# Reordering TensorE, ScalarE and VectorE inside a step of the merged message stage of a four-layer graph network

## The edit

TensorE's step g had the order: first node half of g-1, end sums of g, sum of equal targets of g-2, second node half of g-1, flip of g, second products of g-1, first products of g. It becomes: flip of g, second products of g-1, first node half of g, end sums of g+1, first products of g, sum of equal targets of g-1, second node half of g. The end sums of group 0 come ahead of the loop. ScalarE takes the ReLU of the hidden layer (`hidden`), and the load of the edge attributes that follows it, behind `u` instead of at the head of its step. VectorE adds the bias of the messages behind the node work, ahead of the divisions, instead of at the head of its step. No instruction is added or taken away, and no buffer changes.

```diff
@@ VectorE, step(g, k, s)
                 e = s % 2
-                if past(g, 2):
-                    messages(g - 2, e)
                 dve.wait_ge(src_in[e], 16 * T * (half(k, s) + 1))
@@
                 if past(g, 2):
                     for i in range(2):
                         node_affine1(g - 2, (s - 2) % NS, i)
+                    messages(g - 2, e)
                 dve.wait_ge(ends_in[e], 32 * (half(k, s) + 1))
@@ ScalarE, step(g, k, s)
                 e = s % 2
-                if past(g, 1):
-                    hidden(g - 1, 1 - e)
-                    if ahead(g, groups):
-                        attributes(g + 1, 1 - e)
                 act.wait_ge(src_in[e], 16 * T * (half(k, s) + 1))
@@
                 last.then_inc(u_ready, 1)
+                if past(g, 1):
+                    hidden(g - 1, 1 - e)
+                    if ahead(g, groups):
+                        attributes(g + 1, 1 - e)
                 if past(g, 2):
                     sums_out(g - 2, e)
@@ TensorE, step(g, k, s)
                 e = s % 2
-                if past(g, 1):
-                    node_sum(g - 1, (s - 1) % NS, 0)
-                end_sums(g, k, s)
-                if past(g, 2):
-                    sum_equal(g - 2, e)
-                if past(g, 1):
-                    node_sum(g - 1, (s - 1) % NS, 1)
                 pe.wait_ge(u_ready, g + 1)
@@
                 if past(g, 1):
                     to_messages(g - 1, 1 - e)
+                node_sum(g, s, 0)
+                if ahead(g, groups):
+                    end_sums(g + 1, k + 1 if s + 1 == NS else k, (s + 1) % NS)
                 pe.wait_ge(src_t_ready, g + 1)
@@
                                  stop=True).then_inc(hid_made, 1)
+                if past(g, 1):
+                    sum_equal(g - 1, 1 - e)
+                node_sum(g, s, 1)
+            end_sums(0, 0, 0)
             sweep(pe, groups, step, NS)
             last = groups - 1
-            node_sum(last, last % NS, 0)
-            sum_equal(last - 1, (last - 1) % 2)
-            node_sum(last, last % NS, 1)
             to_messages(last, last % 2)
             sum_equal(last, last % 2)
```

## The program it belongs to

```python
# layer 0: attention over edges; the segment sums are already in a table in DRAM (num, denom, degree)
x = x + segment_sum(alpha[:, None] * h[col], row) / denom
h = relu(layernorm(x))
# layer 1, edge part
msg_input = concatenate([h[src], h[dst], edge_attr_4], axis=-1)
messages = relu(msg_input @ W_msg1 + b_msg1) @ W_msg2 + b_msg2
agg = segment_sum(messages, dst, num_segments=n)
```

## Where the time went without the edit

| what | value |
|---|---|
| time, median of 3 runs (lowest, highest) | 5010.6 us (5003.78, 5014.44) |
| the profiled execution: time, span | 5011.65 us, 5010.0 us |
| mean granted TensorE clock of the span | 0.801 |
| busy share of the span: TensorE, VectorE, ScalarE, GpSimd | 65%, 53%, 52%, 57% |
| the stage, from its first to its last bias add of messages | 1031.2 to 2004.8 us, 49 groups |
| busy from 1500 to 1700 us (200 us): TensorE, VectorE, ScalarE, GpSimd | 157.5, 144.1, 99.4, 138.8 us |
| the same stretch: granted clock, DMA share | 0.84, 0.66 |

### Profiler output for the unedited kernel

One profiled execution on the slowest core, in us unless ns is written; L12 is line 12 of the kernel. 1 busy time (PEld: TensorE's weight loads), 2 busy tenths in 40 slices (PEclk: granted clock), 3 DMA queues, 4 the chain that ended last, 5 costly groups with the idle time before them and its releaser, 6 DMA issues. The chain is left out here.

```text
span 5010.0 us, 66566 instructions
## 1 busy us (share of the span) xinstructions
PE 3245.4 (65%) x14308; PEld 2194.0 (44%) x14308; DVE 2637.1 (53%) x9367; ACT 2594.6 (52%) x6523; POOL 2861.6 (57%) x2454
## 2 busy tenths in 40 slices
PE   0222112277777777799996888888699999622222
PEld 0111111144444444455553655555477777522222
DVE  2444444267777777588884333333388888511111
ACT  3555555345555544688884433333399999500000
POOL 3777777656666666222224777777411111377777
PEclk9555555588888888899998888998899999855555
DMA  8555555556666665455553333333334444333333
GB/s 310 147 147 147 145 141 146 142 162 179 179 179 180 182 185 140 151 205 200 206 204 109 69 67 66 67 66 66 73 132 142 141 142 141 105 59 61 59 59 47
DMA packets 417101, 669.78 MB, mean 134 GB/s; under 512 B 91554, under 2 KB 195175, under 8 KB 415324
## 3 DMA queue, kind: packets, MB, share of 16 engines
q1 hardware_dynamic: 237286, 441.38, 26.5%
q0 software_dynamic: 172480, 193.43, 20.4%
q10 hardware_dynamic: 7222, 33.88, 1.8%
HBM read 358.61 MB, written 309.81 MB: 133 GB/s over the span
## 5 line engine op out<-in xcount | busy, mean ns | idle before, releaser
L266 POOL DMA_INDIRECT agg<-msg_out,msg_target x392 | 628.2, 1602 | 304.2 <-DVE msg_target L253 113.1
L242 PE MATMUL att_sums<-att_val,att_same 128*128 128x130 f32 x784 | 184.3, 429 | 760.9 <-ACT att_val L456 402.3
L242 PEld LDWEIGHTS att_sums<-att_val,att_same 128*128 128x128 f32 x784 | 171.8, 332 | 773.1 <-issue 773.1
L289 POOL DMA_INDIRECT att_x_ends<-in_x,att_idx x392 | 389.2, 993 | 178.9 <-issue 114.3
L242 PE MATMUL conv_sums<-conv_x_dst,conv_same 128*128 128x128 f32 x784 | 180.3, 423 | 461.0 <-DMA conv_x_dst<-xw,conv_idx 218.4
L289 POOL DMA_INDIRECT msg_a_ends<-agg,msg_idx x392 | 384.0, 980 | 139.9 <-issue 117.9
L1219 POOL TENSOR_TENSOR gru_inv<-gru_var,power 128x4 f32<-128x4 f32 x98 | 146.7, 1497 | 506.9 <-DVE gru_var L1256 506.9
L1450 POOL DMA_DIRECT2D out_rows<-ff_res x98 | 53.0, 541 | 632.3 <-ACT ff_xw L1614 630.6
L242 PEld LDWEIGHTS conv_sums<-conv_x_dst,conv_same 128*128 128x128 f32 x784 | 168.0, 325 | 473.4 <-issue 273.4
L266 POOL DMA_INDIRECT out_rows<-conv_out,conv_target x196 | 315.0, 1607 | 89.7 <-issue 66.8
L266 POOL DMA_INDIRECT agg<-att_out,att_target x196 | 316.2, 1613 | 84.8 <-issue 54.3
(11 more groups left out here) (193 smaller groups left out, 10143.5 us busy)
## 6 DMA issues: line engine op xcount, KB each, us to landing
msg_nagg<-agg SPq DMA_DIRECT2D x98, 260.0 KB, 8.0
x<-msg_nx SPq DMA_DIRECT2D x98, 260.0 KB, 7.2
gru_x<-x SPq DMA_DIRECT2D x98, 260.0 KB, 2.7
agg<-zero SPq DMA_DIRECT2D x49, 512.0 KB
ends_x<-att_x_ends SPq DMA_DIRECT2D x49, 512.0 KB, 2.7
ends_h<-att_h SPq DMA_DIRECT2D x49, 512.0 KB, 4.0
msg_row<-in_dst_row SPq DMA_DIRECT2D x98, 256.0 KB, 4.0
msg_nx<-in_x SPq DMA_DIRECT2D x98, 256.0 KB, 7.2
```

The lines of the kernel that those rows point to most:

```text
L242: product = nc.tensor.matmul(sums[:, j, 0:columns], K.same[:, s, i, (j - first) * P:(j - first + 1) * P], rows[:, s, i, :], start=(i == fi ...
L266: pool.indirect_dma_start(table[:, :], bass.IndirectOffsetOnAxis(ap=K.target[:, s, j:j + 1], axis=0), out[:, s, j, :], None, compute_op=AL ...
L289: pool.indirect_dma_start(rows[:, s, j, :], None, source[:, :], bass.IndirectOffsetOnAxis(ap=K.idx[:, r, at + j:at + j + 1], axis=0)).then ...
```

## Expected

The prediction took a 20.4 us loop across engines as the bound, falling to 17.5 us, then GpSimd at 18.7 us: 1.7 us less in 49 steps is 83 us, giving 4928 us, 4885 to 4985 in 8 cases of 10.

## On the chip

Slower: a run takes 0.72% more time than it did.

The changed kernel takes 5044.2 us (5041.1 to 5045.3, four runs) beside 5008.2 us (5003.8 to 5014.4, four runs): ratio 1.0072, 95% interval 1.0059 to 1.0085, so it is 36 us slower. The whole difference lies in the changed stage. From the first to the last bias add of messages it takes 1010.2 us (1025.7 to 2035.9) after 973.6 us before (1031.2 to 2004.8), 36.6 us more over 48 intervals, 21.05 us each in place of 20.28 us. The stage's first steps and its end are quicker than the rest: between 1100 and 1900 us VectorE's denominators come every 21.6 us (1106.72 to 1884.42, 36 steps), and every 20.5 us before (1114.00 to 1894.65, 38 steps).

The account below looks back on a forecast made before the run.

Parts of the forecast that it names:

- The first products lie on TensorE's loop: Loop across engines in the merged message stage: moving the first products (3.4 us) out cuts its 20.4 us step to 17.0.
- GpSimd's wait of 1.6 us a step for the targets goes away: GpSimd's step in the message stage: VectorE's shorter loop should take away its 1.6 us wait for targets.
- The landing of transfers stays as it is: GpSimd's step: its 1.5 us wait for the adds before to land remains; longer landing of gathers was not forecast.
- GpSimd comes next, at 18.7 us a step: After TensorE's loop, GpSimd sets the message stage's step: 18.7 to 19 us with its landing wait left, 18.7 taken.
- The risk named: TensorE's queue: end sums ahead of first products stop it if rows land late; 1 us a step, about 5060; slower 0.08.
- Half a microsecond for the messages: VectorE's messages between node half and divisions: half a microsecond allowed, making the loop 17.5 us instead of 17.0.

## Afterwards

### Why the prediction was wrong

The forecast was 4928 us, 83 us faster; measured was 5044 us, 36 us slower than before.

The main cause: with the first products out of TensorE's loop, another loop set the step, one of two steps' length: VectorE writes the targets at the end of its step, GpSimd adds by them and then gathers, the gathered rows land (their transfer is complete), VectorE starts the step after next with them. And the new order made this loop longer: every second step of VectorE now ended early, the batch of bulk loads that starts with the end of a step ran beside the last gathers, and they landed 5.1 us after their issue instead of at most 2.2 us. Cutting either link alone shows it: with the targets written early in VectorE's step the changed kernel took 4970.6 us, with the bulk loads held until the gathers had landed 4978.9 us, and with both 4973.4 us.

- *The first products lie on TensorE's loop, and taking them out shortens it by 3.4 us.* Right that they lie on it; the whole 3.4 us never showed in the time, since other bounds came first. With the end sums put back behind the products, and all else left as changed, the kernel took 5007.4 us, the time of before. In the changed kernel TensorE's wait for u fell from 4.6 to 1.6 us a step, and with the targets written early a step took 19.9 us instead of 20.5 us (means between 1100 and 1900 us).
- *GpSimd's wait of 1.6 us a step for the targets goes away, since VectorE's loop gets shorter.* This step failed. GpSimd's wait grew from 64.1 to 105.6 us in 800 us. VectorE's step can't end earlier at will: it begins with rows that GpSimd gathers, and GpSimd's step begins with targets that VectorE writes. The forecast took one direction of this for granted. The trace of before had the numbers: 18.97 us of VectorE, 0.93 us to GpSimd, 18.84 us of GpSimd and 2.16 us of landing are 40.9 us for two steps, two periods of 20.4 us. Of these only VectorE's part held a wait that the change could take (4.25 us for the node sum): 36.7 us, 18.3 us a step, was the floor of this loop, and only if the landing stayed at 2.2 us and no new wait came into VectorE's part. Neither held: VectorE's part took 17.18 and 18.28 us in two successive long steps, not 14.7 us, because waits for the end sums and for the second node half, and the messages, came into it.
- *The landing of transfers stays as it is.* This was the silent half of the same step, and it is where the change turned from a small gain into a loss: the loop of two steps measured 41.9 and then 43.9 us after 40.9 us before, and the landing had grown by 2.9 us and more. Where the last gathers were landing the changed kernel had a DMA share of 0.98 at 352 GB/s; with the loads held it was 0.17 at 44 GB/s and the landing took 1.7 us. The Trainium skill says the same in "DMA: Bandwidth & Descriptors", under "Issuing engines are not separate DMA queues": transfers that SyncE, ScalarE or GpSimd start run on the same 16 DMA engines and interleave. The trace agrees: beside the bulk loads of one queue the gathers of the other landed about 3 us later (5.1 us against 1.7 us with the loads held).
- *GpSimd comes next, at 18.7 us a step.* Not shown, and too low in size. With the targets early and the loads held GpSimd had almost no wait for another engine left, but at 19.85 us a step: its waits for its own adds were not 1.5 us but 88.0 us in 40 steps, 2.2 us. That it then sets the step stays open, as the kernel before, with the targets written early, has it just as filled at 20.5 us.
- *The risk named: end sums ahead of the products stop TensorE where the rows land late.* The place was right: TensorE stood 152 us in 800 us there, and with the end sums put back behind the products the loss was gone (5007.4 us). The 1 us a step of this risk, 5060 us, came near the measured time, but it was assumed and not worked out. Standing there need not make the kernel slower than before: with the targets early TensorE still stood 79 us in 800 us ahead of the end sums, and the kernel was faster than before. In the changed kernel the standing also cost clock: after 7.16 us without work the first end sums ran at a granted clock of 0.50, 1.2 GHz, 2.07 us a pair instead of 1.02 us, and the divisions behind them came later. The Trainium skill describes this pattern in "TensorE: Matmul & The Clock Gate", under "HAM oscillation — how this bites in real kernels": a wait for data between batches lets each next batch start slow. The trace agrees. How much of the 36 us this is was not isolated by a run: VectorE's waits for the end sums came to 26.9 us in 800 us (4.6 + 22.3), while the mean granted clock of the same stretch rose from 0.83 to 0.88.
- *Half a microsecond for the messages in front of the divisions.* In the changed kernel it cost nothing: with the messages back at the head of the step the kernel took 5044.8 us.

### What to carry to other kernels

Before shortening one loop across engines, add up every other loop that passes the same engines, also those that close only after two steps: what it sums to without the waits that the change takes away is the least that it can come to, and its landing times and waits must be those of the new order. Here the sum alone, 18.3 us a step, would not have shown the loss; the longer landing and the new waits of VectorE made it. An engine that finishes early also starts early whatever hangs on its end; look up which transfers those are and beside which short, awaited ones they will now run. A wait that shows up in every second step, 18 or 19 times in 37 steps, was the mark of such a loop here.

### What the runs showed of the hardware

Four gathers of 128 rows, issued one after the other, had landed 1.7 us after the last one's issue ended when the DMA engines were quiet (share 0.17), and 5.1 us after it beside bulk loads (share 0.98, 352 GB/s). For a pair of accumulating adds in the kernel before it was about 6.5 us: the next pair, which waits until the pair ahead of it has landed, started that long after the end of its issue (1506.69 to 1513.18), in a stretch in which the DMA engines moved 344 GB/s.
